# Four buffers for pairs of leaf blocks, an earlier copy of the probabilities, and a leaf's second weights taken by VectorE

## The chip, the cores and the metric

The kernel runs on one core of one Trainium2 chip, as one launch. The metric is the time of one execution on the device in microseconds (us); the figure before is the median of three runs. Engines are called by the names of the profile: PE is TensorE (PEld its weight loads), DVE is VectorE, ACT is ScalarE, POOL is GpSimd, and SP is the engine that issues most transfers (DMAs).

## The reference, cut to what matters

The program is a decoder of two layers of width 256 over 2 sequences of 1024 tokens: self-attention, cross-attention to 77 rows of context, and a feed-forward part, each behind a layer norm and with a residual. The change lies in the last of the six sublayers alone. That one sends every token through three trees (q, k, v). A tree has 16 leaves; each leaf is a small two-layer net (256 to 64 to 256), and a token goes through the one leaf that four yes-or-no decisions pick. The three results are then the queries, keys and values of one attention with a single head of width 256:

```python
def _fff(x, node_w, node_b, w1, b1, w2, b2):
    cur = 0
    for _ in range(4):
        score = einsum('nd,nd->n', xf, node_w[cur]) + node_b[cur]
        cur = 2 * cur + 1 + (score >= 0)
    sel = one_hot(cur - 15, 16)
    hidden = relu(einsum('nd,ldh->lnh', xf, w1) + b1[:, None, :]) * sel.T[:, :, None]
    return einsum('lnh,lho->no', hidden, w2) + sel @ b2

q, k, v = _fff(x, q_...), _fff(x, k_...), _fff(x, v_...)
attn = softmax(einsum('bqd,bkd->bqk', q, k) / 16)
x = x + einsum('bqk,bkd->bqd', attn, v)
```

## The kernel before, in words

The kernel is written engine by engine: each engine has its own program, in an order fixed by hand, and the engines meet at semaphores that count up (`then_inc`, `wait_ge`). Nothing is scheduled by a planner in the part that matters here: the order on each engine is the order in the code.

**Last sublayer, sorting.** VectorE decides the leaf of each token for all three trees and works out a slot for each token, so that tokens of one leaf lie together in blocks of 128 slots. There are 31 blocks a tree (`NBLK`), so 93 for the three trees, which come in the order k, v, q (`TREES`). POOL writes the normalised tokens to their slots in DRAM, `leaf_in`, with 16 indirect DMAs a tree (L1607, the "puts"). The index of each block's leaf stands in `blk_leaf`.

**Block loop.** For block b the work is:

1. SP loads a pair of blocks (256 KB) into one of two buffers `xb` (`rows_in`, L1816). Before it loads pair g + 2 it waits until PE has transposed pair g (`turn`).
2. PE transposes the block into PSUM (`turn`, L785); VectorE copies the result to `xb_t` (`take_rows`, L1457).
3. ScalarE reads the leaf's index into a register (`value_load`, L1014) and copies the leaf's first weights to `wb1` (L1015) and its second weights with their bias to `wb2` (L1017), both three buffers deep (`take_leaf`). Before it takes leaf b it waits for the second matmul of block b - 3.
4. PE multiplies by the first weights (`hidden`, L795), ScalarE applies bias and ReLU (`relu`, L1025), PE multiplies by the second weights (`leaf_rows`, L803).
5. VectorE copies the result to `ob` (`give_rows`, L1466), two buffers of one pair each; SP stores each pair to `leaf_out` (L1828). Before VectorE writes a pair into `ob` it waits for the store of the pair two before (L1465).

The order on PE in iteration b is `turn(b + 1)`, `hidden(b)`, `leaf_rows(b - 1)`; on ScalarE `take_leaf(b + 1)`, `relu(b)`; on VectorE `take_rows(b + 1)`, `give_rows(b - 1)`; on SP `rows_in(g + 2)`, then the wait for both copies of pair g, then its store. Behind the store of pair 15 SP also loads the third tree's weight tables (`tree_weights(2)`, 2 MB, L1650 to L1654). When all stores of a tree are done, POOL gathers its rows back token by token (L1618, 16 indirect DMAs a tree).

**Attention of the last sublayer.** For each of 16 tiles t of 128 queries: `turn_back(t)` transposes the probabilities of tile t on PE (8 transposes, L855); `scores(t + 1)` computes the next tile's scores (L844); `queries_turn(t + 2)` transposes queries (L836); `values(t)` multiplies the transposed probabilities by the values (L865). VectorE's order in iteration t is `maxima(t + 1)` (L1478, L1480; waits for `scores(t + 1)`), then the copy of one half of the transposed probabilities to SBUF (L1491), then `weigh(t - 1)` (L1499, L1500), which adds the finished tile to `x`. ScalarE copies the other half (L1058) and computes the exponentials (L1052). `values(t)` waits for both copies:

```python
def values(t):
    pe.wait_ge(f["ptev"], t + 1)
    pe.wait_ge(f["ptev_v"], t + 1)
```

Of the kernel before, what the change touches and what calls it, by code (L numbers as in the profile page):

```python
# [20 lines left out]
ACT = mybir.ActivationFunctionType  # L21
AX = mybir.AxisListType

P = 128
B, S, D = 2, 1024, 256
N = B * S
NT = N // P
# [8 lines left out]
NLEAF, LEAFW, NNODE = 16, 64, 15  # L36
NBLK = N // P + NLEAF - 1
# [173 lines left out]
def decoder_kernel(nc, d, out):  # L211
    ctx = ExitStack()
    with ctx:
# [28 lines left out]
        nodes = sb("nodes", [P, KD, 48])  # L242
# [11 lines left out]
        def cut(words, dt=F32):  # L254
            a = arena[:, top[0]:top[0] + words]
            top[0] += words
            assert top[0] <= AW, top[0]
            return a if dt == F32 else a.bitcast(dt)
# [115 lines left out]
        blk_sum = cut(NBLK)  # L374
        f_slot = cut(NT)
        f_slots = [cut(NT, U32) for _ in range(3)]
        xb = [cut(2 * D).rearrange("p (s n) -> p s n", s=2) for _ in range(2)]
        xb_t = [cut(KD * P).rearrange("p (k n) -> p k n", k=KD) for _ in range(2)]
        wb1 = [cut(KD * P).rearrange("p (k n) -> p k n", k=KD) for _ in range(3)]
        wb2 = [cut(ROWW) for _ in range(3)]  # L380
# [45 lines left out]
        def vlink(v, ins):  # L426
# [11 lines left out]
            "tp", "dt", "h", "hev", "y", "yev", "b2", "st0", "st1", "xadd")}  # L438
        m.update({f"get{i}": sem(f"moe_get{i}") for i in range(4)})
        f = {n: sem("fff_" + n) for n in (  # L440
            "nodes", "nd", "oh", "cum", "cumrd", "xs", "xl", "tab0", "tab1", "in0", "in1", "turn", "xt", "bw", "hm", "hr",
            "om", "oc", "b1", "b1in", "st0", "st1", "one", "kturn", "kcopy", "qturn", "qcopy", "sc", "mx", "ex",
            "ptp", "ptev", "ptev_v", "o", "oev")}
        for i in range(3):
            f.update({f"{n}{i}": sem(f"fff_{n}{i}") for n in ("slots", "blocks", "put")})
# [39 lines left out]
        def _(pe):  # L485
# [278 lines left out]
            def leaves():  # L764
# [13 lines left out]
                def turn(b):  # L778
                    i, r = divmod(b, NBLK)
                    g = i * 16 + r // 2  # L780
                    pe.wait_ge(f[f"in{g % 2}"], 16 * (g // 2 + 1))
                    if b >= 2:
                        pe.wait_ge(f["xt"], b - 1)
                    for k in range(KD):
                        mm = pe.transpose(ps[:, b % 2, k * P:(k + 1) * P], xb[g % 2][:, r % 2, k * P:(k + 1) * P],  # L785
                                          ident[:, :])
                    mm.then_inc(f["turn"], 1)

                def hidden(b):
                    pe.wait_ge(f["xt"], b + 1)  # L790
                    pe.wait_ge(f["bw"], 2 * b + 2)
                    if b >= 2:
                        pe.wait_ge(f["hr"], b - 1)
                    for k in range(KD):
                        mm = pe.matmul(ps[:, 2 + b % 2, 0:P], wb1[b % 3][:, k, :], xb_t[b % 2][:, k, :],  # L795
                                       start=(k == 0), stop=(k == KD - 1))
                    mm.then_inc(f["hm"], 1)

                def leaf_rows(b):
                    pe.wait_ge(f["hr"], b + 1)  # L800
                    if b >= 2:
                        pe.wait_ge(f["oc"], b - 1)
                    pe.matmul(ps[:, 4 + b % 2, 0:D], hb[b % 2][:, :], wb2[b % 3][:, 0:D],  # L803
                              start=True, stop=True).then_inc(f["om"], 1)
# [94 lines left out]
        def _(act):  # L899
# [101 lines left out]
            def leaves():  # L1001
                def take_leaf(b):
                    i, r = divmod(b, NBLK)
                    tab = i % 2
                    if r == 0:
                        act.wait_ge(f[f"tab{tab}"], TAB * (i // 2 + 1))
                        act.wait_ge(f["b1"], 16 * 6)
                        act.activation(leaf_w2[tab][0:LEAFW, :, D:D + 1].rearrange("p (c a) n -> p a c n", a=2),
                                       leaf_b1[0:LEAFW, TREES[i], :, :].unsqueeze(3), ACT.Copy).then_inc(f["b1in"], 1)
                        act.wait_ge(f["b1in"], i + 1)  # L1010
                        act.wait_ge(f[f"blocks{i}"], 1)
                    if b >= 3:
                        act.wait_ge(f["om"], b - 2)
                    leaf = act.value_load(blk_leaf[i][0:1, r:r + 1], min_val=0, max_val=NLEAF - 1)  # L1014
                    act.activation(wb1[b % 3][:, :, 0:LEAFW].unsqueeze(2), leaf_w1[tab][:, :, bass.ds(leaf, 1), :], ACT.Copy)\  # L1015
                       .then_inc(f["bw"], 1)
                    act.activation(wb2[b % 3][0:LEAFW + 1, :].unsqueeze(1),  # L1017
                                   leaf_w2[tab][0:LEAFW + 1, bass.ds(leaf, 1), :], ACT.Copy).then_inc(f["bw"], 1)

                def relu(b):  # L1020
                    act.wait_ge(f["hm"], b + 1)
                    if b >= 2:
                        act.wait_ge(f["om"], b - 1)
                    act.wait_ge(f["bw"], 2 * b + 2)
                    act.activation(hb[b % 2][0:LEAFW, :], ps[0:LEAFW, 2 + b % 2, 0:P], ACT.Relu,  # L1025
                                   bias=wb2[b % 3][0:LEAFW, D:D + 1]).then_inc(f["hr"], 1)

# [47 lines left out]
        def _(dve):  # L1075
# [313 lines left out]
            def leaves():  # L1389
# [63 lines left out]
                def take_rows(b):  # L1453
                    dve.wait_ge(f["turn"], b + 1)
                    if b >= 2:
                        dve.wait_ge(f["hm"], b - 1)
                    dve.tensor_copy(xb_t[b % 2][:, :, :], ps[:, b % 2, 0:D].rearrange("p (k n) -> p k n", k=KD))\  # L1457
                       .then_inc(f["xt"], 1)

                def give_rows(b):  # L1460
# [4 lines left out]
                        dve.wait_ge(f[f"st{g % 2}"], 16 * (g // 2))  # L1465
                    dve.tensor_copy(ob[g % 2][:, r % 2, :], ps[:, 4 + b % 2, 0:D]).then_inc(f["oc"], 1)  # L1466

                take_rows(0)
                for b in range(3 * NBLK):
                    if b + 1 < 3 * NBLK:  # L1470
                        take_rows(b + 1)
                    if b:
                        give_rows(b - 1)
                give_rows(3 * NBLK - 1)

                def maxima(t):
                    dve.wait_ge(f["sc"], t + 1)
                    vlink(dve, dve.tensor_reduce(f_mx[:, t:t + 1], ps[:, 2 * (t % 2):2 * (t % 2) + 2, :]  # L1478
                                                 .rearrange("p a n -> p (a n)"), AX.X, ALU.max))
                    dve.tensor_scalar(f_nmx[:, t:t + 1], f_mx[:, t:t + 1], -(D ** -0.5), None, ALU.mult)\  # L1480
                       .then_inc(f["mx"], 1)
# [1 line left out]
                dve.wait_ge(s_xback, 16 * B + 16)  # L1483
                maxima(0)
                for t in range(NT):
                    if t + 1 < NT:
                        maxima(t + 1)
                    dve.wait_ge(f["ptp"], t + 1)
                    if t >= 2:
                        dve.wait_ge(f["o"], t - 1)  # L1490
                    dve.tensor_copy(f_pt[t % 2][:, 4:8, :], ps[:, 5, :].rearrange("p (k n) -> p k n", n=P))\  # L1491
                       .then_inc(f["ptev_v"], 1)
                    if t:
                        weigh(t - 1)
                weigh(NT - 1)

            def weigh(t):
                dve.wait_ge(f["o"], t + 1)
                vlink(dve, dve.reciprocal(f_rec[:, t:t + 1], f_sum[:, t:t + 1]))  # L1499
                dve.scalar_tensor_tensor(x[:, t, :], ps[:, 6 + t % 2, 0:D], f_rec[:, t:t + 1], x[:, t, :],  # L1500
                                         ALU.mult, ALU.add).then_inc(f["oev"], 1)
# [123 lines left out]
        def _(sp):  # L1625
# [44 lines left out]
            for n in range(SUBLAYERS):  # L1670
# [116 lines left out]
                else:  # L1787
# [21 lines left out]
                    def rows_in(g):  # L1809
                        i, r = divmod(g, 16)  # L1810
                        if r == 0:
                            sp.wait_ge(f[f"put{i}"], 16 * NT)
                        if g >= 2:
                            sp.wait_ge(f["turn"], (g - 2) // 16 * NBLK + min(2 * ((g - 2) % 16) + 2, NBLK))
                        k = min(2, NBLK - 2 * r)
                        sp.dma_start(xb[g % 2][:, 0:k, :],  # L1816
                                     leaf_in[i][2 * r * P:(2 * r + k) * P, :].rearrange("(s p) n -> p s n", p=P))\
                          .then_inc(f[f"in{g % 2}"], 16)

                    rows_in(0)  # L1820
                    rows_in(1)
                    for g in range(48):
                        i, r = divmod(g, 16)
                        if g + 2 < 48:
                            rows_in(g + 2)
                        k = min(2, NBLK - 2 * r)
                        sp.wait_ge(f["oc"], i * NBLK + 2 * r + k)
                        sp.dma_start(leaf_out[i][2 * r * P:(2 * r + k) * P, :].rearrange("(s p) n -> p s n", p=P),  # L1828
                                     ob[g % 2][:, 0:k, :]).then_inc(f[f"st{g % 2}"], 16)
                        if g == 15:  # L1830
                            sp.wait_ge(f["bw"], 2 * NBLK)
                            tree_weights(2)

            for i in range(4):
# [81 lines left out]
```

## Time and profile before

| what | value |
|---|---|
| median of 3 runs | 1962.05 us (1956.47 to 1977.89) |
| profiled execution | 1966.22 us |
| its span, first to last instruction | 1964.1 us |
| PE busy | 1517.6 us (77%) |
| DVE busy | 1180.1 us (60%) |
| ACT busy | 880.4 us (45%) |
| mean granted TensorE clock | 0.891 |

The span is what the trace covers; the profiled execution's own time is 2.1 us more. The busy shares are means over six sublayers with different limits, so they say little of a single stage: the stages are read from the views below. In rows of groups the figures behind the bar are busy time and the mean duration of one in ns, and behind the second bar the engine's idle time ahead of the group with what ended it ("issue" is time for which the profile shows no wait). The granted clock is a share of 2.4 GHz.

### The profile page before, as it was taken

Reading aid. Unit: us, or ns where it says so; the run is one execution under the profiler, and the core shown is the slowest. Engines: PE = TensorE matmul, PEld = TensorE weight load, DVE = VectorE, ACT = ScalarE, POOL = GpSimd, SP = SyncE. Lnnn points to the kernel's source line nnn. Section 1 sums busy time; section 2 is a strip of 40 time slices with the busy share of each in tenths; the row PEclk is TensorE's granted clock in tenths of the full one; section 3 lists DMA queues with packets and bytes.
Section 4 is the critical chain, followed back from the end, with each engine's and each line's share of the span. In section 5 each row is a group of like instructions: output and inputs, shape, how many; then the busy total and the mean of one; then the engine's idle time right before and its main releaser. Section 6 shows DMA issues by size and latency. Waiting matters only on the chain.

```text
span 1964.1 us, 23521 instructions
## 1 busy us (share of the span) xinstructions
PE 1517.6 (77%) x8319; PEld 823.9 (42%) x8319; DVE 1180.1 (60%) x2202; ACT 880.4 (45%) x1309; POOL 279.1 (14%) x346
## 2 busy tenths in 40 slices
PE   1799999998269739946799999999688736676887
PEld 1243333334233538833343333334334624563555
DVE  7399899984954711027779899984565633442222
ACT  1317777776126202212227777775344124452221
POOL 3001111000001030035200010000010073233000
PEclk7899999999678959977779999999779669898999
DMA  4832455200073034512902222200780656652000
GB/s 151 189 80 67 112 135 119 34 1 1 22 160 53 29 124 141 164 54 77 212 1 34 34 34 33 34 2 1 181 158 2 174 193 195 188 176 90 11 11 22
DMA packets 126979, 171.89 MB, mean 88 GB/s; under 512 B 22903, under 2 KB 92523, under 8 KB 126736
## 3 DMA queue, kind: packets, MB, share of 16 engines
q1 hardware_dynamic: 111440, 138.60, 30.2%
q0 software_dynamic: 15424, 31.80, 5.1%
q8 instruction: 67, 1.10, 0.3%
q14 instruction: 48, 0.39, 0.1%
HBM read 100.73 MB, written 69.29 MB: 87 GB/s over the span
## 4 chain that ended last, share of the span: by engine, by line
PE 49%; DVE 24%; DMA 10%; issue 9%; ACT 4%; POOL 2%; SPq 2%; ACTq 0%; POOLq 0%; DVEq 0%
PE ps L627 13%; DVE arena L1153 12%; PE ps L574 9%; DMA arena<-leaf_in 5%; PE ps L649 4%; PE ps L865 3%; PE ps L749 3%; PE ps L760 3%; PE ps L844 3%; PE ps L586 2%; ACT arena L974 2%; PE ps L494 2%; PE ps L795 1%; PE ps L803 1%; DVE x L1283 1%
## 5 line engine op out<-in xcount | busy, mean ns | idle before, releaser
L1153 DVE TENSOR_REDUCE arena<-ps 128x2 f32<-128x1024 f32 (+2 forms) x800 | 675.3, 886 | 124.8 <-PE ps L574 68.3
L974 ACT ACTIVATE arena<-ps 128x1024 f32<-128x1024 f32 (+1 forms) x576 | 559.0, 1023 | 284.7 <-PE ps L649 282.6
L574 PE MATMUL ps<-k_stack,q_stack 48*128 48x512 f32 x1024 | 314.4, 487 | 67.5 <-DVE arena L1153 40.5
L627 PE MATMUL ps<-arena 128*32 128x512 f32 x2304 | 317.0, 623 | 4.0 <-ACT norm L966 2.5
L574 PEld LDWEIGHTS ps<-k_stack,q_stack 48*128 48x128 f32 x1024 | 127.8, 188 | 366.8 <-DVE arena L1153 313.6
L649 PE MATMUL ps<-q_stack,k_stack 50*128 50x512 f32 x1024 | 254.3, 435 | 5.4 <-ACT arena L974 2.5
L1580 POOL DMA_DIRECT2D q_stack<-arena x128 | 66.0, 522 | 729.7 <-DVEq L1182 706.4
L649 PEld LDWEIGHTS ps<-q_stack,k_stack 50*128 50x128 f32 x1024 | 128.7, 190 | 50.6 <-ACT arena L974 31.6
L494 PE MATMUL ps<-ident,norm 128*128 128x128 f32 x192 | 45.1, 405 | 108.5 <-DVE norm L1093 108.1
L785 PE MATMUL ps<-ident,arena 128*128 128x128 f32 x186 | 41.0, 307 | 82.0 <-DMA arena<-leaf_in 76.6
L1478 DVE TENSOR_REDUCE arena<-ps 128x1 f32<-128x1024 f32 x16 | 19.6, 1224 | 129.2 <-PE ps L844 129.2
L1457 DVE COPY arena<-ps 128x256 f32<-128x256 f32 x93 | 39.1, 421 | 79.6 <-PE ps L785 79.5
L627 PEld LDWEIGHTS ps<-arena 128*32 128x32 f32 x2304 | 46.4, 109 | 93.4 <-issue 68.3
L494 PEld LDWEIGHTS ps<-ident,norm 128*128 128x128 f32 x192 | 35.6, 221 | 116.0 <-issue 108.3
L865 PE MATMUL ps<-arena 128*128 128x256 f32 x256 | 59.3, 383 | 30.3 <-issue 25.6
L998 ACT ACTIVATE arena<-ps,arena 128x256 f32<-128x256 f32 x64 | 30.3, 473 | 116.6 <-PE ps L749 116.6
L586 PE MATMUL ps<-norm,arena 128*128 128x512 f32 x128 | 64.4, 640 | 14.3 <-DVE arena L1123 13.5
L785 PEld LDWEIGHTS ps<-ident,arena 128*128 128x128 f32 x186 | 25.2, 154 | 103.6 <-DMA arena<-leaf_in 68.1
L1466 DVE COPY arena<-ps 128x256 f32<-128x256 f32 x93 | 39.6, 426 | 47.3 <-PE ps L803 47.3
L569 PE MATMUL ps<-arena 96*128 96x77 bf16 x512 | 40.6, 229 | 33.9 <-DMA arena<-q_parts 21.7
L1025 ACT ACTIVATE arena<-ps,arena 64x128 f32<-64x128 f32 x93 | 33.0, 354 | 69.7 <-PE ps L795 69.5
L865 PEld LDWEIGHTS ps<-arena 128*128 128x128 f32 x256 | 47.2, 189 | 40.4 <-issue 33.2
(225 smaller groups left out, 2081.2 us busy)
## 6 DMA issues: line engine op xcount, KB each, us to landing
arena<-in_moe_w SPq DMA_DIRECT2D x16, 1024.0 KB, 7.9
q_stack<-q_parts SPq DMA_DIRECT2D x192, 64.0 KB, 5.6
k_stack<-k_parts SPq DMA_DIRECT2D x96, 128.0 KB, 6.3
leaf_in<-arena POOLq DMA_DIRECT2D x3, 4096.0 KB, 17.0
arena<-q_parts SPq DMA_DIRECT2D x96, 128.0 KB, 4.9
arena<-leaf_in SPq DMA_DIRECT2D x45, 256.0 KB, 3.4
leaf_out<-arena SPq DMA_DIRECT2D x45, 256.0 KB, 2.3
q_parts<-arena SPq DMA_DIRECT2D x16, 512.0 KB, 9.1
```

The costliest lines, as they stand in the source:

```text
L494: mm = pe.transpose(ps[:, u % 2, (k * 2 + t) * P:(k * 2 + t + 1) * P], xn[:, 2 * u + t, k * P:(k + 1) * P], ident[:, :])
L574: mm = pe.matmul(ps[:, bank + c - first, :], queries(a, gi, j, False, qc * CH + qt * P, P), keys(a, gi, j, False, kc * CH, CH), start=True ...
L586: mm = pe.matmul(ps[:, u % 2, 0:w], wts[which][:, k, hh * P:(hh + 1) * P], src[:, k, c:c + w], start=(k == 0), stop=(k == KD - 1))
L627: mm = pe.matmul(ps[32 * j:32 * j + 32, 4, :], va[:, t, h * VW:h * VW + 32], probs[n % 2][:, j, :], start=(kt == 0), stop=(kt == a.ktiles ...
L649: mm = pe.matmul(ps[0:a.krows, 2 * pr + j % 2, :], keys(a, gi, j, True, kt * P, a.krows), queries(a, gi, j, True, qc * CH, CH), start=True ...
L749: mm = pe.matmul(ps[:, 1 + u % 3, 0:C_], w1e[e % 3][:, k, ht * P:(ht + 1) * P], disp_t[e % 2][:, k, :], start=(k == 0), stop=(k == KD - 1))
L760: mm = pe.matmul(ps[:, 6 + v % 2, 0:D], hid[e % 2][:, ht, c * P:(c + 1) * P], w2e[e % 3][:, ht, :], start=(ht == 0), stop=(ht == F_ // P - 1))
L785: mm = pe.transpose(ps[:, b % 2, k * P:(k + 1) * P], xb[g % 2][:, r % 2, k * P:(k + 1) * P], ident[:, :])
L865: mm = pe.matmul(ps[:, 6 + t % 2, 0:D], f_pt[t % 2][:, kt, :], fv[:, (t // 8) * 8 + kt, :], start=(kt == 0), stop=(kt == S // P - 1))
L974: act.activation(probs[n % 2][0:a.krows, 2 * pr:2 * pr + 2, :], ps[0:a.krows, 2 * pr:2 * pr + 2, :], ACT.Exp, scale=scale)\
L1153: dve.tensor_reduce(dst, src, AX.X, ALU.max).then_inc(s["mfree"], 1)
L1580: pool.dma_start(q_stack[slot][p:p + 1, qc, :, :].bitcast(F32) .rearrange("p j (q n) -> p (j q) n", n=P), row_parts[8 * par:8 * par + 8, h ...
```

## The change

`xb` has four buffers in place of two, with four semaphores. SP first issues four loads, and in the loop it stores pair g first and then loads pair g + 4. ScalarE's copy of the second weights is gone; VectorE makes it, with a register load of its own, between `take_rows(b + 1)` and `give_rows(b - 1)`, under a semaphore of its own (`bw2`), for which `relu` and `leaf_rows` wait. In the attention VectorE's order becomes `weigh(t - 1)`, the copy of the probabilities, `maxima(t + 1)`.

```diff
-        xb = [cut(2 * D).rearrange("p (s n) -> p s n", s=2) for _ in range(2)]
+        xb = [cut(2 * D).rearrange("p (s n) -> p s n", s=2) for _ in range(4)]
...
                 def hidden(b):
                     pe.wait_ge(f["xt"], b + 1)
-                    pe.wait_ge(f["bw"], 2 * b + 2)
+                    pe.wait_ge(f["bw"], b + 1)
...
                 def leaf_rows(b):
                     pe.wait_ge(f["hr"], b + 1)
+                    pe.wait_ge(f["bw2"], b + 1)
...
-                    act.activation(wb2[b % 3][0:LEAFW + 1, :].unsqueeze(1),
-                                   leaf_w2[tab][0:LEAFW + 1, bass.ds(leaf, 1), :], ACT.Copy).then_inc(f["bw"], 1)
...
                 def relu(b):
...
-                    act.wait_ge(f["bw"], 2 * b + 2)
+                    act.wait_ge(f["bw2"], b + 1)
...
+                def take_leaf_rows(b):
+                    i, r = divmod(b, NBLK)
+                    if r == 0:
+                        dve.wait_ge(f[f"tab{i % 2}"], TAB * (i // 2 + 1))
+                        dve.wait_ge(f["b1in"], i + 1)
+                        dve.wait_ge(f[f"blocks{i}"], 1)
+                    if b >= 3:
+                        dve.wait_ge(f["om"], b - 2)
+                    leaf = dve.value_load(blk_leaf[i][0:1, r:r + 1], min_val=0, max_val=NLEAF - 1)
+                    dve.tensor_copy(wb2[b % 3][0:LEAFW + 1, :].unsqueeze(1),
+                                    leaf_w2[i % 2][0:LEAFW + 1, bass.ds(leaf, 1), :]).then_inc(f["bw2"], 1)
+
+                take_leaf_rows(0)
                 take_rows(0)
                 for b in range(3 * NBLK):
                     if b + 1 < 3 * NBLK:
                         take_rows(b + 1)
+                        take_leaf_rows(b + 1)
                     if b:
                         give_rows(b - 1)
...
                 for t in range(NT):
-                    if t + 1 < NT:
-                        maxima(t + 1)
+                    if t:
+                        weigh(t - 1)
                     dve.wait_ge(f["ptp"], t + 1)
                     if t >= 2:
                         dve.wait_ge(f["o"], t - 1)
                     dve.tensor_copy(f_pt[t % 2][:, 4:8, :], ps[:, 5, :].rearrange("p (k n) -> p k n", n=P))\
                        .then_inc(f["ptev_v"], 1)
-                    if t:
-                        weigh(t - 1)
+                    if t + 1 < NT:
+                        maxima(t + 1)
...
-                        if g >= 2:
-                            sp.wait_ge(f["turn"], (g - 2) // 16 * NBLK + min(2 * ((g - 2) % 16) + 2, NBLK))
+                        if g >= 4:
+                            sp.wait_ge(f["turn"], (g - 4) // 16 * NBLK + min(2 * ((g - 4) % 16) + 2, NBLK))
...
-                    rows_in(0)
-                    rows_in(1)
+                    for g in range(4):
+                        rows_in(g)
                     for g in range(48):
                         i, r = divmod(g, 16)
-                        if g + 2 < 48:
-                            rows_in(g + 2)
                         k = min(2, NBLK - 2 * r)
                         sp.wait_ge(f["oc"], i * NBLK + 2 * r + k)
                         sp.dma_start(leaf_out[i][2 * r * P:(2 * r + k) * P, :].rearrange("(s p) n -> p s n", p=P),
                                      ob[g % 2][:, 0:k, :]).then_inc(f[f"st{g % 2}"], 16)
+                        if g + 4 < 48:
+                            rows_in(g + 4)
                         if g == 15:
-                            sp.wait_ge(f["bw"], 2 * NBLK)
+                            sp.wait_ge(f["bw"], NBLK)
+                            sp.wait_ge(f["bw2"], NBLK)
                             tree_weights(2)
```

## Rows read from the trace of the kernel before

**Rows 1.** Chain that ended last, 1595 to 1795 us: start, length, what.
```profile
1599.64 0.68 PE ps L785 x2
...
1662.10 12.18 DMA arena<-leaf_in
...
1700.79 3.38 DMA arena<-leaf_in
...
1781.73 0.44 DVE arena L1466
```

**Rows 2.** Groups by line, 1400 to 1964 us.
```profile
L865 PE MATMUL ps<-arena 128*128 128x256 f32 x256 | 59.3, 383 | 30.3 <-issue 25.6 <-DVE arena L1491 4.0 <-ACT arena L1058 0.8
...
L1607 POOL DMA_INDIRECT leaf_in<-norm,arena x48 | 47.9, 998 | 103.7 <-DMA norm<-xn_d 89.3 <-issue 14.3
...
L785 PE MATMUL ps<-ident,arena 128*128 128x128 f32 x186 | 41.0, 307 | 82.0 <-DMA arena<-leaf_in 76.6 <-ACT arena L1017 4.8 <-ACT arena L1025 0.5
L1466 DVE COPY arena<-ps 128x256 f32<-128x256 f32 x93 | 39.6, 426 | 47.3 <-PE ps L803 47.3
...
L1017 ACT ACTIVATE arena<-arena 65x257 f32 x93 | 37.4, 402 | 0.2
...
L1402 DVE MEMSET arena<- 64x257 f32 x3 | 0.8, 273 | 0.3
```

**Rows 3.** Windows: busy us (instructions) of PE, PEld, DVE, ACT, POOL, clock, DMA share, GB/s.
```profile
1600.00:1646.00 46.00, 34.12 (x200) 27.42 (x198) 20.24 (x50) 22.46 (x74) 27.90 (x29) 0.90 0.68 217
1646.00:1700.00 54.00, 32.20 (x184) 25.64 (x184) 18.20 (x46) 20.82 (x69) 16.05 (x16) 0.84 0.67 190
1700.00:1781.00 81.00, 60.73 (x391) 49.45 (x391) 35.91 (x89) 45.58 (x144) 15.96 (x16) 0.96 0.55 168
```

**Rows 4.** Timeline of all engines, 1698 to 1712 us: start, length, what.
```profile
1701.49 0.43 DVE L1466 COPY arena<-ps 128x256 f32<-128x256 f32 x1 [0.46 <-PE ps L803]
...
1702.40 0.31 ACT L1015 ACTIVATE arena<-arena 128x128 f32 x1 [0.97 <-PE ps L803]
...
1704.50 0.61 PE L795 MATMUL ps<-arena 128*128 128x128 f32 x4
...
1705.60 0.61 PE L795 MATMUL ps<-arena 128*128 128x128 f32 x4
```

**Rows 5.** Timeline of all engines, 1729 to 1738 us.
```profile
1730.10 1.06 PE L795 MATMUL ps<-arena 128*128 128x128 f32 x4
...
1732.05 0.43 DVE L1466 COPY arena<-ps 128x256 f32<-128x256 f32 x1 [1.28 <-PE ps L803]
...
1732.23 1.06 PE L795 MATMUL ps<-arena 128*128 128x128 f32 x4
...
1732.68 0.31 ACT L1015 ACTIVATE arena<-arena 128x128 f32 x1 [1.12 <-PE ps L803]
```

**Rows 6.** Instructions that touch `leaf_out`, 1590 to 1800 us: the stores' time to landing.
```profile
DMA to landing us min/median/max: 1.8/2.7/11.7
```

**Rows 7.** Timeline of SP, 1654 to 1686 us: what it issued.
```profile
1660.24 0.43 SPq L1650 DMA_DIRECT2D arena<-in_fff_w  x1
...
1664.12 0.36 SPq L1828 DMA_DIRECT2D leaf_out<-arena  x1
```

**Rows 8.** Timeline of all engines, 1879 to 1902 us.
```profile
1879.69 3.70 PE L865 MATMUL ps<-arena 128*128 128x256 f32 x16 [1.95 <-issue]
...
1883.23 1.03 PE L855 MATMUL ps<-ident,arena 128*128 128x128 f32 x8
...
1887.74 1.22 DVE L1478 TENSOR_REDUCE arena<-ps 128x1 f32<-128x1024 f32 x1 [7.56 <-PE ps L844]
...
1889.08 0.69 DVE L1491 COPY arena<-ps 128x512 f32<-128x512 f32 x1
1889.18 1.12 ACT L1052 ACTIVATE arena<-ps,arena 128x1024 f32<-128x1024 f32 x1 [0.84 <-DVE arena L1480]
...
1889.87 3.71 PE L865 MATMUL ps<-arena 128*128 128x256 f32 x16 [1.95 <-issue]
```

More of the change, by code:

```diff
@@ L440, in decoder_kernel @@
         f = {n: sem("fff_" + n) for n in (
-            "nodes", "nd", "oh", "cum", "cumrd", "xs", "xl", "tab0", "tab1", "in0", "in1", "turn", "xt", "bw", "hm", "hr",
-            "om", "oc", "b1", "b1in", "st0", "st1", "one", "kturn", "kcopy", "qturn", "qcopy", "sc", "mx", "ex",
+            "nodes", "nd", "oh", "cum", "cumrd", "xs", "xl", "tab0", "tab1", "in0", "in1", "in2", "in3", "turn", "xt", "bw", "hm", "hr",
+            "om", "oc", "b1", "b1in", "bw2", "st0", "st1", "one", "kturn", "kcopy", "qturn", "qcopy", "sc", "mx", "ex",
             "ptp", "ptev", "ptev_v", "o", "oev")}
@@ L780, in turn @@
                     g = i * 16 + r // 2
-                    pe.wait_ge(f[f"in{g % 2}"], 16 * (g // 2 + 1))
+                    pe.wait_ge(f[f"in{g % 4}"], 16 * (g // 4 + 1))
                     if b >= 2:
@@ L784, in turn @@
                     for k in range(KD):
-                        mm = pe.transpose(ps[:, b % 2, k * P:(k + 1) * P], xb[g % 2][:, r % 2, k * P:(k + 1) * P],
+                        mm = pe.transpose(ps[:, b % 2, k * P:(k + 1) * P], xb[g % 4][:, r % 2, k * P:(k + 1) * P],
                                           ident[:, :])
@@ L1812, in rows_in @@
                             sp.wait_ge(f[f"put{i}"], 16 * NT)
-                        if g >= 2:
-                            sp.wait_ge(f["turn"], (g - 2) // 16 * NBLK + min(2 * ((g - 2) % 16) + 2, NBLK))
+                        if g >= 4:
+                            sp.wait_ge(f["turn"], (g - 4) // 16 * NBLK + min(2 * ((g - 4) % 16) + 2, NBLK))
                         k = min(2, NBLK - 2 * r)
-                        sp.dma_start(xb[g % 2][:, 0:k, :],
+                        sp.dma_start(xb[g % 4][:, 0:k, :],
                                      leaf_in[i][2 * r * P:(2 * r + k) * P, :].rearrange("(s p) n -> p s n", p=P))\
-                          .then_inc(f[f"in{g % 2}"], 16)
-                    rows_in(0)
-                    rows_in(1)
+                          .then_inc(f[f"in{g % 4}"], 16)
+                    for g in range(4):
+                        rows_in(g)
                     for g in range(48):
                         i, r = divmod(g, 16)
-                        if g + 2 < 48:
-                            rows_in(g + 2)
                         k = min(2, NBLK - 2 * r)
```

## The prediction, written before the change was run

> **What bounds the kernel now.** I read the chain of waits first, because the change touches the last sublayer alone, and there two stretches. The block loop runs from its first transpose at 1599.64 us to its last copy at 1782.17 (1781.73 + 0.44), 182.5 us for 93 blocks, 1.96 a block [rows 1]. The reader is to see what the chain consists of: loads of `leaf_in`, one after another. A typical one holds the chain for 3.38 us, the one behind the weight tables for 12.18 [rows 1]. The groups by line agree: PE sat idle 82.0 us ahead of the transposes (L785), 76.6 of them for a load and 4.8 for ScalarE's second copy (L1017) [rows 2]. With two buffers the load of pair g + 2 can't leave before pair g is transposed, and on SP it also stands behind the store of pair g - 1, so each load is asked for late.
>
> The second stretch is the attention. PE sat idle 30.3 us ahead of `values` (L865): 25.6 as "issue", 4.0 for the copy L1491 [rows 2]. The windows then say what is left to win: in the block loop the granted clock is 0.84 to 0.96 and the DMA share 0.55 to 0.68 [rows 3]. That is 0.68 x 46 + 0.67 x 54 + 0.55 x 81 = 112 us of full DMA work, which must fit into whatever the loop becomes.
>
> **Block loop: the floor of each engine.** Where no load was missing, one block followed the next on PE by 1.10 us (1704.50 to 1705.60) [rows 4]; after an idle stretch, at the lower clock, by 2.13 us (1730.10 to 1732.23) [rows 5]. So PE's floor is 93 x 1.10 = 102 us.
>
> ScalarE loses L1017, 402 ns a block [rows 2]. That is 37 us of busy time, but only the 4.8 us above were on the path.
>
> VectorE gains a register load and a 65x257 copy a block. The copy has no VectorE row: the memset of 64x257 at 273 ns is one bound, ScalarE's 402 for the same shape the other [rows 2]; the memset is the same engine, so I take 0.29. The three copies then sum to 0.43 + 0.43 + 0.29 = 1.15 us (L1457's copy has L1466's shape, 426 ns [rows 2]), as much as PE's pace. The register load has no VectorE row either. ScalarE's shows it from outside: VectorE began on the end of the same matmul at 1701.49, ScalarE, which has its register load in between, at 1702.40, 0.91 us later [rows 4]; in the other case 0.63 (1732.05, 1732.68) [rows 5]. The bounds for VectorE are nothing (it is fetched while the copy ahead of it runs) and the whole 0.91. Not hidden, it makes a block 1.15 + 0.91 = 2.06 us; hidden, VectorE stays near 1.15. I take hidden, because what the load waits for (`leaf_rows(b - 2)`) is done before `take_rows(b + 1)` starts, so the fetch can lie beside that 0.43 us copy and beside the wait for `leaf_rows(b - 1)`. Behind the waiting register load stand `give_rows(b - 1)`, which frees a PSUM bank that `leaf_rows(b + 1)` wants, and `take_rows(b + 2)`, for which `hidden(b + 2)` waits: both have about a block of slack.
>
> **What is late next.** A load now leaves six blocks ahead of its use, some 7 us, against the 3.38 of a typical one [rows 1]: hidden. SP's two issues a pair (0.36 us for a store [rows 7], a load much the same) fit into the 2.6 us of a pair. The wait for a tree's puts moves ahead of a store, but all 48 puts are over by about 1637 (29 after 1600 at 0.998 + 14.3/47 us each) [rows 2, 3], the second tree's by 1616, and SP asks for that tree at block 26, about 1633. What did not get more buffers is `ob`: the store of a pair must land before VectorE writes the pair two later, three blocks less one copy after it left. With the median landing of 2.7 us [rows 6] that allows 3 x T - 0.43 = 2.7, T = 1.04; with 4 us, when the DMA engines are fuller, T = 1.48. Between PE's 1.10 and that 1.48 I take T = 1.30, which puts the 112 us of DMA work at a share of 0.84.
>
> The weight tables stay a stall. The store of pair 16 left 3.9 us behind them and, taking the longest landing of 11.7 us for it, was down 15.6 us after they were issued at 1660.24 [rows 6, 7]. Now it leaves 1.3 us sooner, and VectorE wants its buffer five blocks, 6.5 us, after the tables: 15.6 - 1.3 - 6.5 = 7.8 us of stall in place of 12.18. At the start and after this stall PE runs two blocks each at 2.13: 4 x 1.03 = 4 us. Sum: 93 x 1.30 + 8 + 4 = 133 us, 49.5 less than now.
>
> VectorE's new copy reads and writes SBUF alone; in the block loop before, VectorE only reads PSUM, so no row shows such a copy beside POOL's indirect DMAs. If each of them waited for one copy, a put would take 1.30 + 0.40 us at most, and the last would come at about 1648, long before block 56 asks for the third tree: nothing.
>
> The Trainium skill speaks against the change here: its page "SBUF — State Buffer", section "SBUF: two separate sides", says that an fp32 SBUF-to-SBUF copy on VectorE locks GpSimd out of the port pair that both share, so that GpSimd can't write DMA descriptors, and gives 620 ns against 3100 for one transfer. No row of this trace shows it. By that ratio the puts would end near 1745 and the saving in the loop would be gone; it is the fourth rival below.
>
> **Attention.** `values(t)` waits for the copy L1491, which stands behind `maxima(t + 1)` (1.22 us), which needs scores that PE has just finished: so PE idles 1.95 us a step [rows 8]. In the new order the copy can start when `turn_back` is over (1883.23 + 1.03 = 1884.26) and ends at 1884.95, 3.0 us before PE is free for `values` at 1889.87 - 1.95 = 1887.92 [rows 8]. `weigh(t - 1)`, now ahead of the copy, is two instructions on 256 columns or fewer, under 0.9 us together by the 426 ns of L1466 [rows 2], beside the 1.03 of `turn_back`: hidden. Next late is the exponential: it ends at 1889.18 + 1.12 = 1890.30; `values`, started at 1887.92 and 3.54 long (1879.69 to 1883.23), ends at 1891.46, so the next `turn_back` finds it done with some 1 us to spare [rows 8]. Fifteen steps have a next tile: 15 x 1.95 = 29.3 us. If that cover were gone, it would cost 1 us a step at most before it shows.
>
> **Sum.** 1966.2 - 49.5 - 29.3 = 1887.4 for the profiled execution. That execution lies 4.2 us above the median of the runs; the same saving from the median gives 1883, and I predict 1884.
>
> **Rivals.**
>
> 1. *The store return sets the pace.* DMA work at a share near 0.9 makes stores land in 4 us or more, T = 1.48 to 1.65: loop 150 to 165 us, total 1900 to 1916. For it: 112 us of DMA work, two `ob` buffers. Against: before, VectorE never waited there (L1466 waits for PE alone [rows 2]).
> 2. *PE alone is left.* T = 1.10 and a stall of 8 + 4: 114 us, total about 1864. For it: four loads in flight cover any landing but the tables'. Against: VectorE's 1.15, and the DMA share would be 0.98.
> 3. *The register load serialises VectorE.* The other side: T = 1.15 + load. At 0.91 it is 2.06, a loop of 192 us and with the attention's gain about 1942, 1% faster. It decides for slower than before from (182.5 + 29.3)/93 = 2.28 a block, a load of 1.13 us: at 1.5 us the loop is 246 us, and the total 1962 + 64 - 29 = 1997. For it: VectorE's three copies already fill PE's pace, and no row shows its register load. Against: both ScalarE cases are below 1.13.
> 4. *Puts are starved by VectorE's copies.* If a put takes 5.2 us in place of 1.3, the 28 left at 1599 end at 1745, and 31 blocks at 1.30 follow: the loop ends at 1785, total about 1936. Against: copies of 0.29 us in a block of 1.30 leave most of the time free.
> 5. *The attention gains nothing*, because the exponential or the last maxima take the place of the copy: total about 1913. Against: the 1 us of slack.
>
> **Chances.** Forecast (1870 to 1899) 0.54; rival 1 0.18; rival 2 0.11; rival 3 at about 0.9 us 0.06, at over 1.13 us 0.04; rival 4 0.03; rival 5 0.04. The range goes from rival 2 (1864, less a little) to beyond rivals 1 and 5: 1858 to 1922. About 1% is what a measurement of this kernel can tell from no change. Faster by more than that (under 1942) are the forecast, rivals 1, 2, 5, most of 4 and a little of 3: 0.90; within 1% the rest of those, 0.06; slower 0.04.
>
> **What would show it.** In the changed profile the idle time ahead of L785 for loads should fall from 76.6 to under 15 us, the transposes of neighbouring blocks lie 1.1 to 1.4 us apart, and VectorE's `give_rows` wait for a store in one long stall of about 8 us behind the tables. The idle ahead of L865 should fall from 30.3 to about 1, the step of the attention from 10.18 (1879.69 to 1889.87 [rows 8]) to 8.2. I am wrong if `take_rows` or the new copy starts late behind an idle VectorE (rival 3), if the loop is still paced by loads, or if the step of the attention stays above 9.

## The result

The changed kernel took 1898.4 us (median of 4 runs, 1889.5 to 1912.7) against 1967.2 us for the kernel before (4 runs beside it): a ratio of 0.966, 95% interval 0.957 to 0.974. Measured again later with more runs, it took 1889.0 us against 1974.0, a ratio of 0.9575 (0.9542 to 0.9608). The forecast was 1884 with a range of 1858 to 1922. All ratios are of fast executions, and so are all profiles but that of experiment 1, whose execution took 1960.7 us (the other three of that kernel took 1929 to 1939). The profiled execution took 1894.81 us, its span is 1892.7 us.

The spans of the two profiles come apart into three pieces. The block loop is counted from its first transpose to the end of its last `give_rows`.

| piece | before, us | after, us | saved | forecast |
|---|---|---|---|---|
| all that is ahead of the block loop | 1599.6 | 1599.4 | 0.2 | 0 |
| block loop | 182.5 | 143.3 | 39.2 | 49.5 |
| from there to the end of the span | 182.0 | 150.0 | 32.0 | 29.3 |
| span | 1964.1 | 1892.7 | 71.4 | 78.8 |

So the sum missed by 7.4 us, from two terms that missed on opposite sides: the loop saved 10.3 us less than forecast, the stretch behind it 2.7 more.

**The attention, after.** From the timeline of all engines (start, length, what; line numbers are now those of the changed kernel: `turn_back` is L856, `values` L866, VectorE's copy L1504, the exponential L1051):

```profile
1811.35 1.03 PE L856 MATMUL ps<-ident,arena 128*128 128x128 f32 x8
...
1811.74 0.48 DVE L1513 SCALAR_TENSOR_TENSOR x<-ps,arena,x 128x256 f32<-128x256 f32 x1
...
1812.42 0.69 DVE L1504 COPY arena<-ps 128x512 f32<-128x512 f32 x1 [0.19 <-PE ps L856]
...
1815.87 3.63 PE L866 MATMUL ps<-arena 128*128 128x256 f32 x16
...
1817.30 1.11 ACT L1051 ACTIVATE arena<-ps,arena 128x1024 f32<-128x1024 f32 x1 [0.84 <-DVE arena L1493]
...
1819.34 1.03 PE L856 MATMUL ps<-ident,arena 128*128 128x128 f32 x8
```

The reader is to see four things, against [rows 8]. The copy now starts right behind `turn_back`, at 1812.42, and ends at 1813.11, 2.8 us before `values` starts at 1815.87. `values` has no idle time ahead of it in this step (0.8 us in all 16). The exponential ends at 1818.41, 0.9 us before the next `turn_back` starts at 1819.34: that slack is what the forecast relied on. And a step takes 7.99 us where it took 10.18.

**The block loop, after.** Groups by line, 1400 to 1893 us:

```profile
L866 PE MATMUL ps<-arena 128*128 128x256 f32 x256 | 58.2, 379 | 0.8 <-ACT arena L1057 0.8
...
L1465 DVE COPY arena<-ps 128x256 f32<-128x256 f32 x93 | 38.6, 415 | 21.2 <-DMA leaf_out<-arena 17.8 <-PE ps L804 3.2
...
L785 PE MATMUL ps<-ident,arena 128*128 128x128 f32 x186 | 37.8, 288 | 49.8 <-DMA arena<-leaf_in 49.4
...
L1476 DVE COPY arena<-arena 65x257 f32 x93 | 29.1, 313 | 25.6 <-issue 18.8 <-PE ps L804 4.9
```

PE's wait for loads ahead of L785 fell from 76.6 us [rows 2] to 49.4, and two new waits stand on VectorE: 17.8 us of `give_rows` (L1465) for stores, which it never waited for before, and 18.8 us of "issue" ahead of the new copy (L1476), which is where its register load lies. One thing about the 76.6 and the 49.4 has to be read from the waits, whose columns are total, times and longest. Before:

```profile
PE ps L785 <- DMA arena<-leaf_in: 76.6, 31, 28.5
```

After:

```profile
PE ps L785 <- DMA arena<-leaf_in: 49.4, 12, 28.2
...
DVE arena L1465 <- DMA leaf_out<-arena: 17.8, 8, 14.0
```

The longest wait, 28 us, is the same in both and ends with the loop's first transpose: it is the wait for the sorted rows ahead of the loop. Inside the loop the loads cost PE 48 us before and 21 after. The prediction read the whole 76.6 as the loop's.

Most of the 21 is one stall. SP's timeline and then that of all engines, both of after:

```profile
1645.64 0.50 SPq L1663 DMA_DIRECT2D arena<-in_fff_w  x1
...
1647.93 1.46 SPq L1839 DMA_DIRECT2D leaf_out<-arena  x1
1649.43 2.46 SPq L1829 DMA_DIRECT2D arena<-leaf_in  x1
```

```profile
1665.41 0.43 DVE L1465 COPY arena<-ps 128x256 f32<-128x256 f32 x1 [13.97 <-DMA leaf_out<-arena]
...
1666.42 0.69 PE L785 MATMUL ps<-ident,arena 128*128 128x128 f32 x2 [14.08 <-DMA arena<-leaf_in]
```

SP issued the third tree's tables at 1645.64, the next store at 1647.93 and the next load at 1649.43. The store landed after 17.4 us (the longest of `leaf_out`, 11.7 before [rows 6]), and VectorE, which wanted its buffer, stood still for 14 us. The load was as late: it is the one that PE waits for until 1666.42, 17 us after its issue. So two waits lie side by side here, one for a store and one for a load.

The windows over the whole loop (busy us of PE, PEld, DVE, ACT, POOL, granted clock, DMA share, GB/s) show what did not change. A transfer counts as a whole in the window in which it starts, so a share can pass 1. Before:

```profile
1599.60:1782.10 182.50, 128.10 (x776) 103.19 (x776) 75.15 (x186) 88.86 (x285) 60.31 (x61) 0.91 0.62 187
```

After:

```profile
1599.40:1742.70 143.30, 119.64 (x776) 99.82 (x776) 93.11 (x278) 59.80 (x194) 60.51 (x61) 0.93 0.78 238
```

0.62 x 182.5 and 0.78 x 143.3 are 113 and 112 us: the DMA engines' work is the same, in a shorter time.

### The profile page after: what moved, and what is told of

The parts are those of the page before. It is cut to its first block, busy times and chain, and to the rows that moved or that the text cites. A ratio compares the mean times of both kernels' runs of the same rounds, so it can differ in the third digit from the quotient of the medians.

```text
span 1892.7 us, 23808 instructions
## 1 busy us (share of the span) xinstructions
PE 1502.8 (79%) x8319; PEld 819.2 (43%) x8319; DVE 1201.1 (63%) x2295; ACT 850.6 (45%) x1216; POOL 279.8 (15%) x346
## 4 chain that ended last, share of the span: by engine, by line
PE 50%; DVE 24%; DMA 9%; issue 8%; ACT 4%; POOL 2%; SPq 2%; DVEq 0%; POOLq 0%; ACTq 0%
PE ps L627 13%; DVE arena L1152 13%; PE ps L574 10%; PE ps L649 4%; DMA arena<-leaf_in 3%; PE ps L845 3%; PE ps L749 3%; PE ps L760 3%; PE ps L866 3%; PE ps L586 2%; ACT arena L975 2%; PE ps L494 1%; PE ps L795 1%; PE ps L804 1%; DVE x L1282 1%
## 5 line engine op out<-in xcount | busy, mean ns | idle before, releaser
L785 PE MATMUL ps<-ident,arena 128*128 128x128 f32 x186 | 37.8, 288 | 49.8 <-DMA arena<-leaf_in 49.4
L1620 POOL DMA_INDIRECT leaf_in<-norm,arena x48 | 48.3, 1007 | 104.7 <-DMA norm<-xn_d 90.4
L985 ACT ACTIVATE arena<-ps 128x256 f32<-128x256 f32 x64 | 24.5, 383 | 86.9 <-PE ps L683 86.9
L795 PE MATMUL ps<-arena 128*128 128x128 f32 x372 | 61.5, 289 | 1.6 <-DVE arena L1456 0.6
L1016 ACT ACTIVATE arena<-arena 128x128 f32 x93 | 28.9, 311 | 72.8 <-issue 29.2
L845 PE MATMUL ps<-arena 128*128 128x512 f32 x128 | 60.7, 619 | 0.5 <-ACT arena L1041 0.5
L749 PE MATMUL ps<-arena 128*128 128x256 f32 x256 | 59.3, 392 | 0.9 <-DVE arena L1364 0.9
L866 PE MATMUL ps<-arena 128*128 128x256 f32 x256 | 58.2, 379 | 0.8 <-ACT arena L1057 0.8
```

The lines of the kernel that those rows point to most:

```text
L749: mm = pe.matmul(ps[:, 1 + u % 3, 0:C_], w1e[e % 3][:, k, ht * P:(ht + 1) * P], disp_t[e % 2][:, k, :], start=(k == 0), stop=(k == KD - 1))
L845: mm = pe.matmul(ps[:, 2 * (t % 2) + kc, :], fq_t[:, k, t * P:(t + 1) * P], fk_t[:, k, (t // 8) * S + kc * CH:(t // 8) * S + (kc + 1) * CH ...
L866: mm = pe.matmul(ps[:, 6 + t % 2, 0:D], f_pt[t % 2][:, kt, :], fv[:, (t // 8) * 8 + kt, :], start=(kt == 0), stop=(kt == S // P - 1))
```

## The experiments

All lengths below are from one profile each. The changed kernel's own loop was 143.3 and 142.4 us in two profiles, so a difference of 1 us says nothing, and the stall behind the tables alone was 14.1 us in the one and 12.1 in the other; what stands ahead of the loop moved between 1591 and 1623 us from one execution to the next, which is why whole times scatter more than the effects in question.

**1. The attention's order alone.** VectorE's three calls as in the changed kernel, all else as before:

```diff
-                    if t + 1 < NT:
-                        maxima(t + 1)
+                    if t:
+                        weigh(t - 1)
...
-                    if t:
-                        weigh(t - 1)
+                    if t + 1 < NT:
+                        maxima(t + 1)
```

> The kernel before with VectorE's new order in the attention alone (weigh, copy, maxima). Theory: the attention's gain stands by itself: its step goes from 10.18 to 8.0 us, the stretch from the end of the block loop to the end of the span from 181.9 to 150 us, the block loop stays at 182 us, ratio to before about 0.984. Rival: the gain needs the shorter block loop ahead of it (other clock, other gathers): the stretch stays above 160 us.

Measured: loop 183.5 us, the stretch behind it 152.4, a step of 8.0, ratio 0.980 (0.973 to 0.986). The gain stands by itself: it needs no shorter loop ahead of it.

**2. The buffers and SP's order.** Four `xb` and SP's new order; ScalarE copies both weights, the attention is as before:

```diff
-        xb = [cut(2 * D).rearrange("p (s n) -> p s n", s=2) for _ in range(2)]
+        xb = [cut(2 * D).rearrange("p (s n) -> p s n", s=2) for _ in range(4)]
...
```

> The kernel before with the four load buffers and SP's new order alone; ScalarE still copies both weights, the attention is as before. Theory: the late loads were the loop's bound, so nearly the whole gain of the loop comes with the buffers: loop 143 to 148 us in place of 182.5, ratio about 0.98. Rival: with the loads hidden, ScalarE with its register load and three instructions a block is next, and the loop stops at 155 to 165 us, ratio about 0.99; then moving the copy to VectorE is what gives the rest.

Measured: loop 140.7 us, ratio 0.976 (0.969 to 0.983). All of the loop's gain comes with the four buffers and SP's new order (the two were not tried apart): the loop is no longer than the whole change's, so ScalarE with both copies was not next.

**3. The copy on VectorE alone**, with two load buffers:

```diff
-                    act.activation(wb2[b % 3][0:LEAFW + 1, :].unsqueeze(1),
-                                   leaf_w2[tab][0:LEAFW + 1, bass.ds(leaf, 1), :], ACT.Copy).then_inc(f["bw"], 1)
...
+                    leaf = dve.value_load(blk_leaf[i][0:1, r:r + 1], min_val=0, max_val=NLEAF - 1)
+                    dve.tensor_copy(wb2[b % 3][0:LEAFW + 1, :].unsqueeze(1),
+                                    leaf_w2[i % 2][0:LEAFW + 1, bass.ds(leaf, 1), :]).then_inc(f["bw2"], 1)
...
```

> The kernel before with the second weights' copy on VectorE alone; two load buffers, the attention as before. Theory: the loads still set the pace, so only the few waits for ScalarE's copy go: loop 177 to 183 us, ratio 0.997 to 1.0. Rival: VectorE's register load delays give_rows and so the store and the load behind it on SP: loop 186 us or more, ratio above 1.002.

Measured: ratio 1.0017 (0.9975 to 1.006), which tells nothing apart; the loop of its profile is 189.7 us against 182.5, on the rival's side. The rival's reason is argued, not shown by itself: with the loads as the bound, a late `give_rows`, which now stands behind the register load, makes a late store, and the store a late load behind it on SP.

**4. The changed kernel with the copy given back to ScalarE** (the diff of experiment 3 backwards).

> The changed kernel with the second weights' copy given back to ScalarE. Theory (the copy's engine matters little): loop 143 to 148 us, ratio to before 0.965 to 0.968 as the changed kernel. Rival (ScalarE is next): loop 155 to 165 us, ratio 0.972 to 0.977. Third: VectorE's register load is the new bound, and without it the loop is shorter than the changed kernel's 143 us.

Measured: loop 137.8 us, ratio 0.958 (0.951 to 0.965). The loop is 5.5 us shorter than the changed kernel's, which looks like the third theory; the table behind experiment 6 shows that most of it is not. The ratio alone could not have told, as the changed kernel later gave 0.9575 itself.

**5. No register load on VectorE**, the copy always of leaf 0:

```diff
-                    leaf = dve.value_load(blk_leaf[i][0:1, r:r + 1], min_val=0, max_val=NLEAF - 1)
...
-                                    leaf_w2[i % 2][0:LEAFW + 1, bass.ds(leaf, 1), :]).then_inc(f["bw2"], 1)
+                                    leaf_w2[i % 2][0:LEAFW + 1, 0:1, :]).then_inc(f["bw2"], 1)
```

> The changed kernel without VectorE's register load: the copy of the second weights stays on VectorE but always takes leaf 0, so the second matmul of a block uses the wrong leaf's weights; the work is the same otherwise. Theory: it is the register load, standing between VectorE's copies, that makes the loop some 5 us longer than with ScalarE's copy (143.3 against 137.7 and 140.7 us): loop 136 to 140 us. Rival: it is the 0.3 us copy itself that fills VectorE: loop stays at 142 to 145 us.

**6. The register load twice.**

```diff
                     leaf = dve.value_load(blk_leaf[i][0:1, r:r + 1], min_val=0, max_val=NLEAF - 1)
+                    leaf = dve.value_load(blk_leaf[i][0:1, r:r + 1], min_val=0, max_val=NLEAF - 1)
```

> The changed kernel with VectorE's register load done twice a block. Theory: a register load on VectorE is exposed in part, so a second one adds its full length to a block where VectorE is the last: with 0.4 to 0.6 us for some 80 blocks the loop grows to 165 to 195 us. Rival (it is hidden beside the copies): loop within 3 us of 143.

Measured: a loop of 138.3 us without it, 143.3 with one, 171.4 with two. The ratios are 0.965 (0.956 to 0.974) without and 0.977 (0.968 to 0.985) with two; the second load shows in the times too (1914.7 us or more in every run, 1911.2 or less without), the first does not. The groups of VectorE's copy in the loop, without, then with two:

```profile
L1475 DVE COPY arena<-arena 65x257 f32<-65x257 f32 x92 | 27.9, 303 | 0.0
```

```profile
L1477 DVE COPY arena<-arena 65x257 f32 x92 | 27.9, 303 | 71.6 <-issue 70.7 <-PE ps L804 0.9
```

The idle time ahead of the copy goes 0, 18, 71 us with none, one and two. The copy itself costs nothing that shows: the loop is 138.3 us with the copy on VectorE and no register load, 137.8 with both on ScalarE. The register load has rows of its own, of VectorE's sequencer (min, median and max in ns; changed kernel):

```profile
L1475 DVEq TENSOR_LOAD <-arena x93: 297/319/917, 1579.7 to 1739.6; - x93
L1475 DVEq FUSED_REGOPS  x93: 190/190/216, 1580.5 to 1739.9; - x93
```

With a third row of 23 ns that is 0.53 us. The second one lengthens the loop by 28.1/93 = 0.30 us a block, over half of its length.

The 5.0 us between none and one must not be read the same way. In each profile PE has one long wait ahead of L785 inside the loop, the one behind the tables:

| kernel | loop, us | longest wait of PE for a load | the rest |
|---|---|---|---|
| changed kernel | 143.3 | 14.1 | 129.2 |
| changed kernel, second profile | 142.4 | 12.1 | 130.3 |
| experiment 2: both copies on ScalarE, attention as before | 140.7 | 10.4 | 130.3 |
| experiment 4: both copies on ScalarE | 137.8 | 9.4 | 128.4 |
| experiment 5: no register load | 138.3 | 10.8 | 127.5 |
| experiment 6: two register loads | 171.4 | 8.5 | 162.9 |

Of the 5.0 us 3.3 are that wait, and of experiment 4's 5.5 us 4.7. The wait is shortest with two register loads, so its length does not follow their number; what sets it is open. In the rest experiments 2 and 4, which have the same loop, differ by 1.9 us; the changed kernel's 129.2 and 130.3 against 127.5 to 130.3 without VectorE's register load is hardly more. So one register load a block costs 0 to 0.03 us, the second 0.30.

**7. Four store buffers.**

```diff
-        ob = [cut(2 * D).rearrange("p (s n) -> p s n", s=2) for _ in range(2)]
+        ob = [cut(2 * D).rearrange("p (s n) -> p s n", s=2) for _ in range(4)]
...
```

> The changed kernel with four store buffers in place of two. Theory: VectorE's waits for a store go (17.8 us, of which 14 behind the weight tables and some 4 elsewhere), but behind the tables the loads are late as well, so of the 14 us stall at least half stays: loop 132 to 138 us. Rival A: the stall was the store's alone: loop 126 to 131. Rival B: the tables' 2 MB fill the DMA engines whatever the buffers: loop 141 to 144.

Measured: loop 142.8 us, ratio 0.964 (0.953 to 0.974). Rival B by its number: VectorE's waits for stores are gone, and PE's longest wait for a load of `leaf_in` is still 12.2 us. The stall was never the store's alone: the load behind the tables is as late.

**8. The tables in eight pieces** of 256 KB, one behind each of the stores 15 to 22:

```diff
...
-                            tree_weights(2)
+                        if 15 <= g < 23:
+                            tree_piece(g - 15)
```

> The changed kernel with the third tree's weight tables loaded in eight pieces of 256 KB, one behind each of the stores of pairs 15 to 22, in place of 2 MB at once. Theory: no store or load stands behind 2 MB any more; each waits for one piece, under 1 us: the stall of 14 us falls below 4, loop 130 to 135 us. Rival: the DMA engines are full in that stretch (share 0.99) whatever the order: the same time is lost in smaller waits, loop 140 to 144.

Measured: loop 135.8 us, ratio 0.960 (0.950 to 0.970). Between the two, nearer the theory: 7.5 us are won, and 14 was the stall. The longest store fell from 17.4 us to 8.0, but in the stretch of the tables the DMA engines are full. Its window of 20 us there:

```profile
1653.00:1673.00 20.00, 13.86 (x89) 11.00 (x89) 10.85 (x32) 6.72 (x23) 7.34 (x8) 0.96 1.04 274
```

**9 to 11. The versions together**, all on one chip: the changed kernel; with the copy back on ScalarE and the tables in pieces; and that with four store buffers.

> The changed kernel again, beside the two versions that follow, on one chip. Expected: loop 142 to 145 us, the stretch behind it 149 to 151, ratio to before 0.96 to 0.967.

> The changed kernel with the second weights' copy given back to ScalarE and the third tree's tables in eight pieces. Theory: the two savings add, 5 us for the register load and 7.5 us for the pieces: loop 129 to 132 us, ratio 0.953 to 0.96. Rival: both end at the same bound, the DMA engines, which hold some 112 us of work and show a share near 1 in the tables' stretch: loop 134 to 137, no better than the pieces alone.

> The same with four store buffers as well. Theory: in the version with pieces VectorE still waited 6.8 us for stores; without the waits the loop is 124 to 129 us. Rival: as with four store buffers alone, the wait moves to the loads and nothing is won: loop within 2 us of the version without them.

| version | loop, us | ratio to before (95%) | median, us |
|---|---|---|---|
| changed kernel | 142.4 | 0.9575 (0.9542 to 0.9608) | 1889.0 |
| ScalarE's copy, tables in pieces | 136.7 | 0.9576 (0.9537 to 0.9615) | 1886.4 |
| the same, four store buffers | 139.0 | 0.9569 (0.9529 to 0.9608) | 1890.3 |

The rivals were right: 5 and 7.5 us don't add up to 12.5 (136.7 us against experiment 8's 135.8), and four store buffers won nothing (2.3 us longer, just past the 2 us named). The changed kernel's ratio came out just below the 0.96 to 0.967 expected. The table above has one reason: most of the 5 us were a shorter stall behind the tables, and the tables in pieces leave no such stall to shorten. In two windows of the second version the reader sees besides two bounds that take turns:

```profile
1654.00:1674.00 20.00, 12.58 (x86) 10.36 (x86) 7.80 (x22) 9.40 (x31) 7.57 (x8) 1.00 1.02 272
1674.00:1694.00 20.00, 19.14 (x125) 15.79 (x124) 11.34 (x31) 13.40 (x47) 1.75 (x2) 1.00 0.64 199
```

In the tables' stretch the DMA share is 1.02 and PE is busy for 12.6 us of 20; right behind it PE is busy for 19.1 of 20 and the DMA share is 0.64. What saves work of PE in the second kind of stretch saves nothing in the first. No version is measurably faster than the changed kernel.

**12. No load of the third tree's tables**; its blocks use the first tree's.

```diff
...
-                            tree_weights(2)
```

> The changed kernel without the load of the third tree's weight tables: its blocks use the first tree's tables, so their results are another tree's; all other work stays. It prices the tables. Theory: their 2 MB hold stores and loads back once, for about 14 us, and PE runs its next blocks at the lower clock for 2 us more: loop 125 to 129 us in place of 143. Rival: the DMA engines are what the loop waits for all along, so that only their 7 us of work (2 MB at some 290 GB/s) go: loop 134 to 138 us.

Measured: loop 134.5 us, ratio 0.957 (0.951 to 0.964). The rival's number: of a stall of 14 us only 9 come back. Its reason is not shown: in no window of 20 us is the DMA share above 0.87. What the profile shows is that short waits take the place of the long one. Inside the loop PE waits for loads 15 times, 2.3 us at most and 14.0 in all; in the changed kernel those are 21.2, of which 14.1 in the stall and 7.1 elsewhere. That the DMA engines catch up while the loop stands still, so that fewer loads are late behind it, is argued.

## Why the prediction was right, and where it missed

- *Loads asked for late bound the loop.* Right; experiment 2 gives all of the loop's gain for the buffers and SP's order. But 28.5 of the 76.6 us were the wait ahead of the loop, so the forecast that this idle time would fall under 15 missed: it is 49.4, of which 21 lie in the loop.
- *The register load lies beside the other copies.* Right as far as these profiles can tell: taken at nothing, it costs 0 to 0.03 us a block, near the lower of the bounds named for it (0 to 0.91). Rival 3, where it serialises VectorE, is ruled out for one load a block, and experiment 6 shows that over half of a second one no longer fitted. But the move of the copy to VectorE gained nothing either: the loop is no longer with both copies on ScalarE.
- *The tables' stall.* This step missed: 7.8 us forecast, 14.1 and 12.1 measured. The forecast charged it to the store alone and took the loads as hidden, six blocks or some 7 us ahead of their use; the load behind the tables came 17 us after its issue, and with four store buffers PE still waited 12.2 us for it. The store's landing was mis-sized as well: 17.4 us, not the 11.7 of before. In the changed kernel three loads left within 4.4 us ahead of the tables, the last 0.5 us ahead; but so they did in experiment 2 (within 4.7 us), where no store took over 13.1 us to land. So the order of issue alone does not explain the 17.4, and its cause stays open.
- *The pace of 1.30 us a block.* Close: 143.3 less 14.1 for the stall and the 4 us taken for the lower clock leave 125.2, 1.35 a block. But 1.30 was chosen between two bounds, and the upper one (1.48) goes by a landing of 4 us that no row of before gives, so that it came so near is in part luck. That the stores would set the pace at two `ob` buffers (rival 1) is not what happened: four of them won nothing. The time alone could hardly have told: 1898.4 lies at the edge of the forecast's 1870 to 1899, next to rival 1's 1900 to 1916.
- *The attention.* Right in its mechanism, with 7.99 us a step for 8.23: 15 x (10.18 - 7.99) = 32.9 us for 29.3. The idle time of 1.95 was not the whole gap: `values` and its first weight load now start (1815.87, 1815.77) before the query transposes ahead of them end (1816.04).
- *POOL's puts beside VectorE's new copies* (rival 4). Right that they cost nothing. In the changed kernel's trace (the 48 puts, min, median and max in ns, then VectorE's copies):

```profile
L1620 POOL DMA_INDIRECT leaf_in<-norm,arena x48: 983/985/1462, 1573.8 to 1635.4; - x48
```

```profile
L1476 DVE COPY arena<-arena x93: 278/292/551, 1581.0 to 1740.3; 65x257 f32 x93
```

  The puts' median (985 ns) and the start of the last one (1635.4 us) are what they were before: nothing was starved. Some of VectorE's copies took up to 551 ns in place of 292; of the 48 that lie beside no indirect DMA of POOL none took over 294. The section "SBUF: two separate sides" of the Trainium skill's page "SBUF — State Buffer" says that whichever side of the shared ports starts first makes the other wait; the trace agrees in so far as the long copies at 1721.34 and 1723.97 (0.53 and 0.52 us) lie beside POOL's gathers, and those after the gathers ended, at 1724.4, are back at 0.29. The ratio of 620 to 3100 ns did not appear here.

## What to carry to other kernels

Read an idle total with its longest wait beside it: one wait ahead of a stage can be a third of the sum. When loads are given more buffers, look for what else is late on the same queue, here a 2 MB table load ahead of small stores, and expect back less than the stall it makes, because short waits can take its place. Before a difference of two loops is put down to the edit, take out the one long stall that varies from profile to profile: here it held most of what looked like the price of a register load. And when a copy moves to another engine, count the register load that goes with it: one fitted beside VectorE's other work, over half of a second did not.

## What the runs showed of the hardware that was not expected

A register load on VectorE is 0.53 us long by its rows; one a block lengthened the loop by 0 to 0.03 us a block, a second by 0.30. With 2 MB of table loads issued at once between them, the slowest of the 48 stores took 12.1 to 17.4 us to land in seven profiles with four load buffers, against medians of 2.8 to 3.4. And the summed DMA work of the loop, share times length, came out at 111 to 113 us in the kernel before, the changed kernel and the version with ScalarE's copy and the tables in pieces (0.81 x 136.7), though the loop's length went from 182.5 to 136.7 us: a fuller schedule did not make the same transfers dearer for the DMA engines.
